# Order of the work at the beginning of attention: pieces of the first unit's heads first, value clears on GpSimd, second batch's statistics later

## What was changed

The first batch's query and key pieces are built in two parts, heads 0 to 3 and then heads 4 to 15, each with its own semaphore; the first unit's transposes wait for the first part only. GpSimd clears the value tile as its first work. VectorE does the second batch's statistics after the first maximum of unit 0, writes the second constants at the end of unit 0, and makes the second batch's normalised queries in unit 1 rather than in unit 0.

```diff
@@ -285,6 +285,8 @@
         pool_passed, dve_passed, pe_passed = sem("pool_passed"), sem("dve_passed"), sem("pe_passed")
         q_built, k_built = sem("q_built"), sem("k_built")
+        q_first, k_first = sem("q_first"), sem("k_first")
+        q0_step, k0_step = sem("q0_step"), sem("k0_step")
         krows_set = sem("krows_set")
         t_done = sem("t_done")
         qk_ready = sem("qk_ready")
@@ -496,12 +498,42 @@
                 g.tensor_tensor(rows, onorm[:, pair, :, :].rearrange("p (u n) c -> p u n c", u=2), rows,
                                 ALU.add).then_inc(x1_ready, 1)
+            def first_keys(heads, step, built):
+                def rows(first, copies):
+                    return kcat[:, 0, :, heads, 0:QK].rearrange("p n h (c d) -> p n h c d", d=DH)[
+                        :, :, :, first:first + 2 * copies - 1:2, :]
+                def per_head(tile):
+                    return tile[:, :, :].rearrange("p (n h) d -> p n h d", n=TPB)[:, :, heads, :]
+                def copy(first, copies, value):
+                    shape = [P, heads.stop - heads.start, copies, DH]
+                    for n in range(TPB):
+                        last = g.tensor_scalar(rows(first, copies)[:, n], value[:, n].unsqueeze(2).to_broadcast(shape),
+                                               1.0, 1.0, ALU.mult, ALU.mult)
+                    return last
+                value = cs[:, tiles(0), :].rearrange("p n (h d) -> p n h d", d=DH)[:, :, heads, :]
+                rest = per_head(krest)
+                copy(1, 3, value).then_inc(step, 1)
+                pool.wait_ge(step, 1)
+                g.tensor_tensor(rest, value, rows(1, 1)[:, :, :, 0, :], ALU.subtract).then_inc(step, 1)
+                pool.wait_ge(step, 2)
+                copy(2, 2, rest).then_inc(step, 1)
+                pool.wait_ge(step, 3)
+                g.tensor_tensor(rows(0, 1)[:, :, :, 0, :], rest, rows(2, 1)[:, :, :, 0, :],
+                                ALU.subtract).then_inc(built, 1)
+            g.memset(vcat[:, :, :, :, DH:QUAD].rearrange("p f n h w -> p (f n h) w"), 0.0).then_inc(values_clear, 1)
+            pool.wait_ge(values_clear, 1)
+            g.memset(vcat[:, :, :, :, DH].rearrange("p f n h -> p (f n) h"), 1.0).then_inc(ones_v_set, 1)
             pool.wait_ge(half_set, 1)
             power(0)
             pool.wait_ge(c0_in, 16)
             pool.wait_ge(krows_set, 1)
-            build_k(0, 0, 0)
-            build_k(0, 0, 1)
+            first_keys(slice(0, HPU), k0_step, k_first)
+            first_keys(slice(HPU, H), k_step, k_built)
             first_v()
             power(1)
             build_k(1, 1, 0)
@@ -609,21 +641,24 @@
                                            mv[:, n, 0:1], rstd[:, n:n + 1], ALU.subtract, ALU.mult)
                 last.then_inc(qhat_ready, 1)
-            def build_q0():
-                rows = qcat[:, 0, :, :, :].rearrange("p n h r -> p (n h) r")[:, :, 0:QK].rearrange(
-                    "p h (c d) -> p h c d", d=DH)
-                whole = qhat[:, :, :].rearrange("p n (h d) -> p (n h) d", d=DH)
+            def first_queries(heads, step, built):
+                rows = qcat[:, 0, :, heads, 0:QK].rearrange("p n h (c d) -> p n h c d", d=DH)
+                whole = qhat[:, :, :].rearrange("p n (h d) -> p n h d", d=DH)[:, :, heads, :]
+                rest = qrest[:, :, :].rearrange("p (n h) d -> p n h d", n=TPB)[:, :, heads, :]
+                m = heads.stop - heads.start
                 dve.wait_ge(qhat_ready, 1)
-                v.tensor_copy(rows[:, :, 0:3, :], whole.unsqueeze(2).to_broadcast([P, TPB * H, 3, DH])).then_inc(q_step, 1)
-                dve.wait_ge(q_step, 1)
-                v.tensor_tensor(qrest[:, :, :], whole, rows[:, :, 0, :], ALU.subtract).then_inc(q_step, 1)
-                dve.wait_ge(q_step, 2)
-                v.tensor_copy(rows[:, :, 3:5, :], qrest[:, :, :].unsqueeze(2).to_broadcast(
-                    [P, TPB * H, 2, DH])).then_inc(q_step, 1)
-                dve.wait_ge(q_step, 3)
-                v.tensor_tensor(rows[:, :, 5, :], qrest[:, :, :], rows[:, :, 3, :], ALU.subtract).then_inc(q_built, 1)
+                for n in range(TPB):
+                    last = v.tensor_copy(rows[:, n, :, 0:3, :], whole[:, n].unsqueeze(2).to_broadcast([P, m, 3, DH]))
+                last.then_inc(step, 1)
+                dve.wait_ge(step, 1)
+                v.tensor_tensor(rest, whole, rows[:, :, :, 0, :], ALU.subtract).then_inc(step, 1)
+                dve.wait_ge(step, 2)
+                for n in range(TPB):
+                    last = v.tensor_copy(rows[:, n, :, 3:5, :], rest[:, n].unsqueeze(2).to_broadcast([P, m, 2, DH]))
+                last.then_inc(step, 1)
+                dve.wait_ge(step, 3)
+                v.tensor_tensor(rows[:, :, :, 5, :], rest, rows[:, :, :, 3, :], ALU.subtract).then_inc(built, 1)
             def second_q(b, j):
@@ -864,7 +899,12 @@
                     ob, oj = back(b, j, 4, UPB)
                     if exists(b):
                         maximum(b, j, 0)
-                    if j == 0 and exists(b + 1):
+                    if b == 0 and j == 0:
+                        for n in range(TPB):
+                            tile_stats(1, n)
+                        merge_stats(1)
+                        variance(1)
+                    if j == (1 if b == 0 else 0) and exists(b + 1):
                         make_qhat(b + 1)
                     if j == 2 and exists(b + 2):
                         tile_stats(b + 2, 0)
@@ -889,6 +929,8 @@
                         v.tensor_copy(row_hi, maxima(j)).then_inc(chi_done, 1)
                         dve.wait_ge(chi_done, j + 1)
                         v.tensor_tensor(row_lo, maxima(j), row_hi, ALU.subtract).then_inc(c_ready, 1)
+                    if b == 0 and j == 0:
+                        second_constants()
                     if b == 1:
                         padding(j)
                     if b == 0 and j == 3:
@@ -905,6 +947,13 @@
                         low(b - 3)
                     if b == B - 2 and j == 3:
                         softmax_start(0)
+            def second_constants():
+                for n in range(TPB):
+                    v.tensor_copy(qcat[:, 1, n, :, R_SLOPE:R_MAX], slopes)
+                    last = v.tensor_copy(kcat[:, 1, n, :, R_SLOPE:R_MAX], cst[:, C_POS + n:C_POS + n + 1].unsqueeze(
+                        2).to_broadcast([P, H, 3]))
+                last.then_inc(consts_set, 1)
             krows = kcat[:, :, :, :, :].rearrange("p f n h r -> p (f n h) r")
             qrows = qcat[:, :, :, :, :].rearrange("p f n h r -> p (f n h) r")
@@ -923,19 +972,8 @@
                     2).to_broadcast([P, H, 3]))
             last.then_inc(consts_set, 1)
             make_qhat(0)
-            build_q0()
-            for n in range(TPB):
-                tile_stats(1, n)
-            merge_stats(1)
-            variance(1)
-            v.memset(vcat[:, :, :, :, DH:QUAD].rearrange("p f n h w -> p (f n h) w"), 0.0).then_inc(values_clear, 1)
-            dve.wait_ge(values_clear, 1)
-            v.memset(vcat[:, :, :, :, DH].rearrange("p f n h -> p (f n) h"), 1.0).then_inc(ones_v_set, 1)
-            for n in range(TPB):
-                v.tensor_copy(qcat[:, 1, n, :, R_SLOPE:R_MAX], slopes)
-                last = v.tensor_copy(kcat[:, 1, n, :, R_SLOPE:R_MAX], cst[:, C_POS + n:C_POS + n + 1].unsqueeze(
-                    2).to_broadcast([P, H, 3]))
-            last.then_inc(consts_set, 1)
+            first_queries(slice(0, HPU), q0_step, q_first)
+            first_queries(slice(HPU, H), q_step, q_built)
             batches(dve, body)
             def gated(c):
@@ -1170,8 +1208,12 @@
             def transposed(b, j, odd):
                 n = UPB * b + j
-                pe.wait_ge(q_built, b + 1)
-                pe.wait_ge(k_built, b + 1)
+                if n == 0:
+                    pe.wait_ge(q_first, 1)
+                    pe.wait_ge(k_first, 1)
+                else:
+                    pe.wait_ge(q_built, b + 1)
+                    pe.wait_ge(k_built, b + 1)
                 wait(pe, qk_ready, n)
                 for a in range(2):
                     for which, cat in enumerate((qcat, kcat)):
```

## The computation

```python
def attention(q, k, v):                    # q = layernorm(x); k = v = ctx
    scores = einsum('bhtd,bhsd->bhts', qh, kh) / sqrt(8)
    attn = softmax(scores + alibi_bias)    # -inf where s > t
    return einsum('bhts,bhsd->bhtd', attn, vh)

x = x + tanh(g_xattn) * attention(layernorm(x), ctx, ctx)
x = x + tanh(g_ffn) * moe(layernorm(x))    # silu(h1) * h3, 16 experts + shared, top-2 gate
```

## The kernel as it stood

| | us |
|---|---|
| median of 3 runs | 232.7 |
| lowest, highest | 232.22, 234.09 |
| the profiled execution's own time | 232.33 |
| its span in the trace | 230.5 |

### Profiler output for the unedited kernel

The page is one execution under the profiler, slowest core; times in us unless marked ns, Lnnn a source line. Parts: engine busy times, 40 slices in busy tenths (PEclk is TensorE's granted clock), DMA queues, the critical chain, the costliest instruction groups (busy, mean ns, idle before and its releaser), DMA issues.

```text
span 230.5 us, 6349 instructions
## 1 busy us (share of the span) xinstructions
PE 212.7 (92%) x2413; PEld 141.4 (61%) x2413; DVE 167.7 (73%) x410; ACT 141.0 (61%) x224; POOL 120.4 (52%) x197
## 2 busy tenths in 40 slices
PE   7668799999999999998989999999999999999992
PEld 2335556666676666766766557786667667666640
DVE  6997799899999899898799599543399954333221
ACT  3215698988978979789788674863452345232401
POOL 1774357588685876858313200139665301965560
PEclk9999999999999999999999999999999999999999
DMA  6990000000000000000000000096870107869111
GB/s 197 273 257 25 4 0 4 9 3 3 0 4 3 3 3 0 4 3 6 3 3 0 3 3 0 10 234 138 206 157 0 45 9 183 187 156 224 30 45 45
DMA packets 17096, 14.30 MB, mean 62 GB/s; under 512 B 5017, under 2 KB 12780, under 8 KB 17068
## 3 DMA queue, kind: packets, MB, share of 16 engines
q1 hardware_dynamic: 16774, 13.48, 24.9%
q10 hardware_dynamic: 294, 0.44, 0.5%
HBM read 12.73 MB, written 1.18 MB: 60 GB/s over the span
## 4 chain that ended last, share of the span: by engine, by line
PE 67%; DVE 20%; issue 6%; ACT 4%; DMA 1%; POOL 0%; DVEq 0%; ACTq 0%; POOLq 0%
DVE negmax L644 10%; PE bank_av L1408 7%; PE bank_st L1408 6%; PE bank_av L1235 5%; PE bank_s L1167 5%; PE bank_t L1180 4%; PE bank_t L1385 3%; PE bank_t L1386 3%; PE bank_t L1387 3%; PE bank_s L1385 3%; PE bank_t L1208 3%; PE bank_s L1387 3%; PE bank_s L1386 3%; PE bank_st L1167 2%; PE bank_ot L1250 2%
## 5 line engine op out<-in xcount | busy, mean ns | idle before, releaser
L644 DVE TENSOR_REDUCE negmax<-bank_s 128x6 f32<-128x768 f32 x64 | 60.8, 951 | 7.2 <-PE bank_s L1196 6.7
L1026 ACT ACTIVATE prob<-bank_st 128x768 f32<-128x768 f32 x64 | 52.2, 815 | 11.2 <-PE bank_st L1224 10.5
L570 POOL TENSOR_TENSOR hid<-u,cb 128x512 f32<-128x512 f32 x32 | 40.4, 1281 | 34.6 <-DMA cb<-combine_scratch 20.0
L1020 ACT COPY qkT<-bank_t 128x1024 bf16<-128x1024 bf16 x32 | 32.3, 1008 | 6.8 <-PE bank_t L1180 6.8
L952 DVE SCALAR_TENSOR_TENSOR u<-bank_t,bcol,s 128x512 f32<-128x512 f32 x18 | 13.5, 749 | 19.2 <-ACT s L1110 14.4
L1167 PE MATMUL bank_s<-maskb 64*128 64x128 bf16 x256 | 18.4, 219 | 9.5 <-DVE negmax L644 7.2
L1110 ACT ACTIVATE s<-bank_t,bcol 128x512 f32<-128x512 f32 x18 | 12.4, 686 | 22.7 <-PE bank_t L1387 22.7
L952 DVE SCALAR_TENSOR_TENSOR u<-bank_s,bcol,s 128x512 f32<-128x512 f32 x17 | 12.7, 749 | 14.8 <-ACT s L1110 8.8
L1167 PEld LDWEIGHTS bank_s<-maskb 64*128 64x128 bf16 x256 | 8.3, 94 | 23.7 <-issue 21.4
L1110 ACT ACTIVATE s<-bank_s,bcol 128x512 f32<-128x512 f32 x17 | 11.7, 687 | 17.8 <-PE bank_s L1387 17.7
L477 POOL TENSOR_SCALAR qcat<-negmax 128x8 bf16<-128x8 f32 x28 | 6.5, 234 | 29.0 <-DVE negmax L651 28.8
(11 more groups left out here) (184 smaller groups left out, 529.8 us busy)
## 6 DMA issues: line engine op xcount, KB each, us to landing
cb<-combine_scratch SPq DMA_DIRECT2D x32, 256.0 KB, 5.7
w<-We_in SPq DMA_DIRECT2D x3, 512.0 KB, 4.0
y_out<-w SPq DMA_DIRECT2D x4, 256.0 KB, 2.2
xs<-x_in SPq DMA_DIRECT2D x1, 896.0 KB, 6.8
cs<-ctx_in SPq DMA_DIRECT2D x1, 896.0 KB, 9.4
maskf<-masks_in ACTq DMA_DIRECT2D x1, 320.0 KB, 4.1
w<-ws_in SPq DMA_DIRECT2D x3, 64.0 KB, 3.7
xs<-x_in SPq DMA_DIRECT2D x1, 128.0 KB, 2.9
```

Of the source, the lines that this page charges most:

```text
L570: g.tensor_tensor(hid[:, r % H_BUFS, :], u[:, c % U_BUFS, :], cb[:, part % CB_BUFS, r % CB_STEP, :], ALU.mult).then_inc(hid_done, 1)
L644: v.tensor_reduce(negmax[:, j % 2, 2 * a:2 * a + 2, :], bank_s[:, :, 0:3 * P].rearrange("p h (n s) -> p h n s", s=P), AX_X, ALU.max, negat ...
L1020: s.copy(qkT[:, j, :, :], ps_t).then_inc(qk_ready, 1)
L1026: s.activation(prob[:, j % 2, 2 * a:2 * a + 2, :], bank_st[:, :, 0:3 * P], ACT.Exp).then_inc(exp_done, 1)
```

## Expected

VectorE was taken as the bound up to 17.09 us. First maximum 2.8 us earlier, less 0.3 (statistics) and 0.8 (constants), leaves 1.7; less 0.3 (queries), net 1.4 us: 231.3 us, 8 in 10 between 229.9 and 232.9.

## Timing with the edit

About level: a run takes 0.4% less time than it did.

| | us |
|---|---|
| median before, this comparison (20 runs) | 232.35 |
| median after (20 runs) | 231.62 (230.69 to 233.11) |
| ratio after to before | 0.996, 95% interval 0.9944 to 0.9976 |
| the profiled execution's own time, after | 232.10 |
| its span in the trace | 230.3 |

The kernel became faster by 0.4%, 0.9 us by the ratio (0.6 to 1.3 us). The predicted 231.3 us lies close; the profiled execution shows only 0.2 us of it in its span.

A forecast was written before the change was run, and what follows sets the result against it.

The forecast's parts named there:

- the clear is what is really saved: VectorE: of the net 1.4 us, what is really saved is the 1.34 us clear that left it.
- splitting costs about what better overlap brings: First batch's pieces in two parts: extra cost and gain from overlap were claimed to about cancel.
- a shift there: At 17 us, second unit's first maximum: a shift reaches the end, as everything later follows by semaphores, not absolute time.
- The first maximum: Unit 0 on VectorE: can start at about 10.6 instead of 13.39 us, 2.8 us earlier.
- the end of the warm-up: TensorE: first transposes wait only for the small product behind the warm-up products, which starts at 7.79 us.
- VectorE's end: VectorE done with the query pieces in two parts at about 10.4 us.
- the split: Query pieces on VectorE: 1.1 us for four heads and 2.5 us for twelve, 0.6 us more in all.
- Giving back: Between first maximum and second unit: part of the 2.8 us is lost again, leaving 1.7 us, then net 1.4 us.
- the second batch's statistics: VectorE, now behind the first maximum where the normalised queries had taken 1.00 us: costs about 0.3 us.
- its constants: Second batch's constants on VectorE, again before the second unit's first maximum at 17.09 us: cost about 0.8 us.
- its normalised queries: Second batch's, moved into the second unit where VectorE had idled some: of 1.0 us about 0.3 us counts.
- The way to the other side: GpSimd's later chain delays the second batch's first transposes and its clears slow VectorE: time about 233.5 us.

## Looking back

### Why the prediction was right, and where it was not

**The main cause.** What made the kernel faster is that the clears of the value tile, 1.34 us and the ones behind them, left VectorE's program ahead of the first maximum. With them moved to GpSimd alone and nothing else changed, the kernel took 231.36 us against 232.67 (ratio 0.9939, 0.9919 to 0.996), and the whole change has 0.996 (0.9944 to 0.9976). The 232.67 us is high, as 11 of the 24 executions behind it lie between 233.33 and 233.89 us; against the other 13 (median 232.33) the clears bring 1.0 us, which is also what the profile shows at the third unit (19.31 instead of 20.28 us). The prediction said in its sum that the clear is what is really saved; that held. It also said that splitting costs about what better overlap brings. As a balance that held too: the two other parts together bring nothing on top of the clears. Without the pieces in parts, though, the later statistics use up what the clears brought: clears and later statistics without the pieces in parts gave 1.0033 (1.0 to 1.0065), no gain at all; clears and pieces in parts without the later statistics gave 0.9967 (0.9946 to 0.9987).

**The path.** The prediction named VectorE as the bound ahead of the second unit, and expected a shift there to reach the end unchanged. The first held only from the first maximum on; ahead of it the chain now runs through TensorE's warm-up (1.17 to 8.36 us). The second held, once GpSimd's work for the second batch is past: in the changed kernel the maxima are 0.30 us earlier at 22 us and 0.25 us earlier at 128 us. The profile lines of all maxima (count, ns, first and last start in us) say the same of the kernels before and after, of the clears moved alone, and of the changed kernel with GpSimd's second-batch work made small, in this order:

```profile
L644 DVE TENSOR_REDUCE negmax<-bank_s x64: 894/957/959, 13.3 to 128.3; 128x6 f32<-128x768 f32 x64
```

```profile
L679 DVE TENSOR_REDUCE negmax<-bank_s x64: 894/957/959, 10.9 to 128.1; 128x6 f32<-128x768 f32 x64
```

```profile
L647 DVE TENSOR_REDUCE negmax<-bank_s x64: 895/957/959, 12.3 to 127.4; 128x6 f32<-128x768 f32 x64
```

```profile
L686 DVE TENSOR_REDUCE negmax<-bank_s x64: 893/957/959, 10.8 to 125.9; 128x6 f32<-128x768 f32 x64
```

The spans follow the last number: 230.5, 230.3, 229.6 and 228.1 us. The first number doesn't tell: the changed kernel starts 2.4 us earlier and ends 0.2 us earlier.

**The first maximum.** Predicted at 10.6 us, 2.8 us earlier; it came at 10.92 us, 2.4 us earlier by the timelines. The step that failed is the end of the warm-up, the 20 products that only keep TensorE busy: the small product behind them was taken to start at 7.8 us. They are the first link of the chain now and took 7.19 us in this execution, 6.68 us before, so that it started at 8.29 us. VectorE's end was near (10.63 us, 10.4 predicted), with a size wrong in it: the split was to cost it 0.6 us more, and its operations for the pieces took 4.12 instead of 2.91 us, 1.2 us more. Half a microsecond of it came back, as the first batch's normalised queries took 0.60 instead of 1.11 us.

**Giving back: the step that failed.** The prediction let 0.3 us go to the second batch's statistics, 0.8 us to its constants and 0.3 us to its normalised queries, and kept 1.4 us. The statistics cost nothing (2.37 us earlier at the first maximum, 2.38 at the second), the constants took 0.8 us as said, and the queries cost nothing (1.00 us earlier at both maxima of the second unit). But it took VectorE's small operations at their usual 0.2 us, and left out that GpSimd's builds for the second batch would run beside them. In the changed kernel a merge of maxima took 0.73 us, a row shift 0.53, a constant 0.64, a merge 0.68 and a cast 0.57, where 0.17 to 0.20 us is free; that is 2.2 us too much. In the kernel before it was 1.3 us (constant 0.68, queries 1.08 instead of 0.59, row shift 0.53). By the timelines the 2.38 us lost 0.8 us to the constants, 0.6 us to the first merge and 0.9 us to the second merge and the cast; 0.2 us came back from a shorter wait for scores. So the profile kept 0.30 us of the 1.4. The proof is the run in which GpSimd's second-batch builds were cut to a sixteenth of the columns: all five fell to 0.2 us, the third unit's first maximum came at 17.80 instead of 20.20 us, and the kernel took 230.05 us. With the same cut the kernel before took 231.43 us. Between these two the change is worth 1.4 us, what the prediction had; its sum fits a kernel without this meeting of VectorE and GpSimd.

The Trainium skill has this in "SBUF — State Buffer", section "Who interferes with whom": VectorE and GpSimd share one pair of SBUF ports, and it is an exclusive lock. A VectorE instruction with two SBUF inputs contends with a GpSimd one that reads SBUF; one in a two-port mode, which a copy or cast can enter, contends with GpSimd, and whoever issues first holds the pair for the whole instruction; a reduction never contends. The trace agrees for the operations with two SBUF inputs, merges and row shifts, held to 0.53 to 0.73 us, and for the 64 maxima, which stay within 894 to 959 ns. Casts were held too (0.57 and 0.64 us in the changed kernel); no run here shows in which mode they ran. By the same section GpSimd's clear, which reads nothing, should not hold up an operation with two SBUF inputs; what the trace shows is that VectorE's memset at 1.64 us, partly beside it (0.72 to 2.10 us), took 0.65 us as before.

**The way to the other side**, GpSimd's later chain making the second batch's transposes wait and its clears slowing VectorE, with 233.5 us, didn't happen in the changed kernel: the transposes ran at 23.65 us, GpSimd had the queries at 20.82 us. GpSimd did slow VectorE, but through the builds and not through the clears.

**The size.** 231.3 us predicted, 231.62 measured; by the ratio 0.9 us was gained where 1.4 was forecast. Part of the closeness is luck: the forecast started from 232.7 us, and the 20 executions of the kernel before had a median of 232.35 us. The profiled execution shows less than the median gain. Single executions spread over 2.4 us after (230.69 to 233.11), and the profile is one of them.

**Left open.** What makes an execution fast or not was not traced: one profile was taken of each kernel. Likely causes, argued and not shown, are the end of the warm-up, which shifts what meets what, and stretches at half clock, which are seen in three of the experiments' profiles. Whether an order exists that keeps the 2.4 us was not tried, nor were the pieces in parts or the later statistics with the clears left on VectorE.

### What to carry to other kernels

Before moving work between VectorE and GpSimd, or moving either in time, lay their timelines side by side: in nearly every case here a small VectorE operation that began inside a long GpSimd one cost what was left of that one, and an engine that is off the critical chain gets onto it this way. Take the part of a change that only removes work and time it alone; here it was worth the whole. Follow a gain through the checkpoints until the differences stand still, since 2.4 us at the first one were 0.3 us at the sixth.

### What the runs showed of the hardware

- The 20 warm-up products of 512 columns lasted 6.68 us in one execution and 7.19 us in another. In the changed kernel 13 of them ran in the 5.4 us up to 6.6 us, 0.42 us each, and the other seven took 0.25 us each on average. Three more of them, at 21.01 us in the kernel before, at a granted clock of 1.00, took 0.65 us, 0.22 us each. The Trainium skill, "TensorE: Matmul & The Clock Gate", section "Wait — 56ns, not 53.3ns?", gives 426.7 and 215.7 ns from start to start for this size at 1.2 and 2.4 GHz; the 0.42 and 0.22 us agree.
- VectorE's small operations and GpSimd's longer ones hold each other up. A merge of 4 numbers took 0.17 us alone and up to 0.73 us beside GpSimd; once a GpSimd operation took 0.69 instead of 0.62 us while a VectorE cast beside it kept its 0.19 us.
- The clock also fell in the middle. With 14 warm-up products the granted clock was 0.50 (1.2 GHz) from 24.0 to 27.4 us, and eight value products took 1.08 us there, 0.64 us at full clock. TensorE had been busy 2.89 of the 4 us before; in the changed kernel's profile it was busy 2.14 of 4 us (16 to 20 us), and the clock stayed at 1.00.
- Of 24 executions of the kernel before in one comparison, 13 took 232.12 to 232.71 us and 11 took 233.33 to 233.89 us, none between. The 11 had a mean granted clock of 0.991 to 0.993; of the 13, eleven had 0.997 or more. A mean near 0.99 alone doesn't tell, as the clock also falls after the last product; 232.33 us was seen at 0.990 too.
